# The transpose of the logits one block later, an early tile's products ahead of the count, and a bank of their own for the last tile's products

## The chip, the cores and the metric

One NeuronCore of a Trainium2 chip runs the whole program. The metric is the device time of one execution in microseconds. Before the change it is 875.29 us, the median of three runs (870.75 to 877.05). TensorE is the matrix engine, VectorE (DVE), ScalarE (ACT) and GpSimd (POOL) are the others, and SyncE (SP) issues most transfers.

## The reference

The input is x of 4 x 1024 rows of 256. Everything is float32.

```python
x = layernorm(x + attn_ref(x))          # a decoder layer with linear "flow" attention, see below
x = layernorm(x + ffn_ref(x))           # a router and 8 experts, each row goes to one of them

# attn_ref, heads of 16:
q, k, v = sigmoid(x @ Wq + bq), sigmoid(x @ Wk + bk), x @ Wv + bv
# four normalisations by cumulative sums over the tokens, then
kv  = cumsum(k (x) (v * src_comp))
h   = layernorm(x + (((q * sink_in / normal) . kv) * sink_alloc) @ Wo + bo)
out = layernorm(h + gelu(h @ W1 + b1) @ W2 + b2)

# ffn_ref:
expert = argmax(softmax(x @ router_w.T))
y      = square(relu(x @ expert_fc[expert])) @ expert_proj[expert].T
```

## The kernel before, in words

The 4096 rows are cut into 8 groups of 512 (four chunks of 128). The first half of the program takes the groups through a pipeline. A period works on five groups at once: stage a (projections and the first sums) of one group, p (the rest of the attention) and h (the first half of the FFN) of the group before, b (the second half of the FFN) of the one before that, then c (the third norm, `c_route` turns its rows, `c_logit` makes the router's logits, `c_back` transposes them) and d (`d_count` counts the rows that go to each expert and scatters them to the experts' places in memory). Each engine has its own written list of steps: `PE_FIRST`, `PE_ORDER` (run once a period) and `PE_LAST` for TensorE, and so on. An engine runs its list strictly in order, and each step waits on semaphores for what it reads and for the banks it writes.

The second half multiplies 39 tiles of 128 rows, each with its expert's matrices. For a tile j: `m_turn` transposes the rows into bank pa (L830), `m_rows` on ScalarE copies them to xsT (L1019), `m_up` multiplies with fc into banks ps0 and ps1 (L845), `m_hidden` on ScalarE and `m_square` on VectorE make the square of the relu (L1026, L1566), `m_down` multiplies with pj into bank pc (L855), `m_finish` on VectorE adds and normalises (from L1576), and `m_store` on GpSimd sends the rows out. Tiles 0 to 5 are early ones: they are full by group 4, and `PE_LAST` mixes their steps with the last groups' ones. The other 33 tiles follow in `three_tiles`.

The steps that the change touches in a period: `c_logit` leaves the logits in bank pm (L801), ScalarE copies them to lgT (L1014), `c_back` transposes lgT (L807) and VectorE's `c_choose` reads it in seven small operations (L1471 to L1486). `d_count` (L812, L815) needs that choice. `p_share2` (L583) makes the shares that VectorE turns into qs (L1383), for which the next projection (L545) waits. `h_up` and `h_down` (L735, L747) are blocks of the FFN, eight of each; ScalarE's gelu (L978) stands between them.

Ahead of the second half, SyncE waits for the last h1b (L1160, GpSimd) and then issues, in this order: rows and fc of tiles 0 to 2, all eight pj matrices (L464, 1 MB each), fc of tile 3. `m_down` of tile 0 first fetches its expert's number (L835) and then waits for all eight pj. ScalarE's first `c_row` (L1002, xrow) of a group waits for the scatter of two groups before, as its buffer is that one's source.

The last tile's `m_down` waits, like every one, until VectorE has added the tile before (L1577) from the same bank.

## Time and profile before

| | us |
|---|---|
| median of 3 runs | 875.29 |
| lowest, highest | 870.75, 877.05 |
| the profiled execution's own time | 875.58 |
| its span in the trace | 873.7 |
| TensorE busy | 817.2 (94%) |
| VectorE busy | 582.7 (67%) |
| GpSimd busy | 303.1 (35%) |
| ScalarE busy | 274.0 (31%) |

The span is what the trace covers; the profiled execution's time is 1.9 us longer. Busy shares say how full an engine is over the whole span. A timeline row gives the start of a group of like instructions, its length, and in brackets how long the engine stood before it and what released it. A matmul's end is modelled, so groups that follow without a gap overlap by a tenth or two.

### The profile page before, as it was taken

What the parts mean: (1) busy time and instruction counts of PE and PEld (TensorE: products, weight loads), DVE (VectorE), ACT (ScalarE), POOL (GpSimd) and SP (SyncE); (2) the same over time, 40 slices, a digit from 0 to 9 for tenths busy, and PEclk for the clock granted to TensorE, in tenths of its full rate; (3) what the DMA queues carried; (4) which work ended last, traced back from release to release, by engine and by line L of the source; (5) the groups of instructions that cost most, each with busy time, mean ns of one, the idle gap of its engine ahead of it and who ended that gap; (6) DMA issues with size and microseconds to landing.
All of it is one profiled execution on the core that took longest, in us unless ns stands there. A gap on an engine that the chain in (4) does not pass through costs nothing.

```text
span 873.7 us, 19477 instructions
## 1 busy us (share of the span) xinstructions
PE 817.2 (94%) x6910; PEld 658.4 (75%) x6911; DVE 582.7 (67%) x1359; ACT 274.0 (31%) x550; POOL 303.1 (35%) x425
## 2 busy tenths in 40 slices
PE   7988899999999999999999898789999999999994
PEld 3466677677677678677677676578999999999993
DVE  6978868888888888888888856646344444444442
ACT  2423323434434434434434233332222222222220
POOL 8201413514614614614614734634222222222222
PEclk9979999999999999999999899999999999999998
DMA  8999994101101101000000000985555555555540
GB/s 261 272 324 313 305 304 127 48 2 33 42 2 39 36 2 48 27 2 27 24 2 27 26 1 2 359 287 169 200 177 183 176 180 183 179 184 178 177 137 1
DMA packets 69718, 110.59 MB, mean 127 GB/s; under 512 B 5261, under 2 KB 54287, under 8 KB 69648
## 3 DMA queue, kind: packets, MB, share of 16 engines
q1 hardware_dynamic: 66240, 101.17, 36.8%
q0 software_dynamic: 3408, 8.46, 2.6%
q8 instruction: 47, 0.77, 0.4%
q14 instruction: 23, 0.19, 0.1%
HBM read 66.94 MB, written 43.58 MB: 127 GB/s over the span
## 4 chain that ended last, share of the span: by engine, by line
PE 89%; DVE 5%; ACT 3%; issue 2%; DMA 0%; POOL 0%; POOLq 0%; SPq 0%; DVEq 0%; ACTq 0%
PE bank L845 16%; PE bank L855 15%; PE bank L735 7%; PE bank L767 7%; PE bank L778 7%; PE bank L747 6%; PE bank L545 5%; PE bank L697 4%; PE bank L661 4%; PE bank L713 4%; PE bank L554 2%; PE bank L689 2%; PE bank L583 2%; PE bank L575 2%; DVE cc L1280 1%
## 5 line engine op out<-in xcount | busy, mean ns | idle before, releaser
L1140 POOL TENSOR_TENSOR rstd<-vare,minus_half 128x1 f32<-128x1 f32 x96 | 54.0, 565 | 281.4 <-DVE vare L1405 281.1
L845 PEld LDWEIGHTS bank<-xsT,fc 128*128 128x128 f32 x1248 | 146.7, 194 | 3.4 <-issue 1.7
L845 PE MATMUL bank<-xsT,fc 128*128 128x128 f32 x1248 | 147.6, 278 | 1.2 <-issue 0.7
L1026 ACT ACTIVATE relu<-bank 128x512 f32<-128x512 f32 x78 | 46.5, 597 | 210.6 <-PE bank L845 210.6
L855 PE MATMUL bank<-pj,act 128*128 x416 | 94.2, 380 | 1.1 <-DVE act L1566 1.1
L1396 DVE TENSOR_TENSOR sm<-bank,upto 128x512 f32<-128x512 f32 x128 | 79.4, 683 | 19.9 <-PE bank L661 19.9
L855 PEld LDWEIGHTS bank<-pj,act 128*128 128x128 f32 x416 | 77.2, 191 | 10.5 <-issue 1.2
L1195 POOL TENSOR_TENSOR mrstd<-mvare,minus_half 128x1 f32<-128x1 f32 x39 | 22.1, 567 | 162.3 <-DVE mvare L1584 162.3
L767 PE MATMUL bank<-n1T,w1s 128*128 128x256 f32 x256 | 69.8, 397 | 3.2 <-ACT hT L995 2.2
L735 PE MATMUL bank<-n1T,w1s 128*128 128x256 f32 x256 | 68.1, 389 | 2.9 <-ACT hT L978 2.4
L778 PE MATMUL bank<-w2s,hT 128*128 128x256 f32 x256 | 66.4, 388 | 1.5 <-ACT hT L995 1.3
L1576 DVE COPY token<-xs 128x1 int32<-128x1 int32 x39 | 6.0, 154 | 92.3 <-PE bank L855 92.2
L747 PE MATMUL bank<-w2s,hT 128*128 128x256 f32 x256 | 64.5, 380 | 0.0
L545 PE MATMUL bank<-xT,wqkvo 128*128 128x512 f32 x112 | 53.4, 623 | 6.6 <-DMA xT<-in_xT 4.2
L767 PEld LDWEIGHTS bank<-n1T,w1s 128*128 128x128 f32 x256 | 48.7, 197 | 13.3 <-ACT hT L995 3.1
L1198 POOL DMA_INDIRECT out_rows<-y,token x39 | 40.4, 1036 | 52.2 <-DVE y L1587 50.9
L778 PEld LDWEIGHTS bank<-w2s,hT 128*128 128x128 f32 x256 | 47.2, 193 | 13.3 <-ACT hT L995 7.3
L995 ACT ACTIVATE hT<-bank,b1s 128x256 f32<-128x256 f32 x64 | 30.2, 472 | 84.9 <-PE bank L767 84.9
L735 PEld LDWEIGHTS bank<-n1T,w1s 128*128 128x128 f32 x256 | 45.9, 191 | 14.3 <-ACT hT L978 4.1
L1566 DVE TENSOR_TENSOR act<-bank,relu 128x512 f32<-128x512 f32 x52 | 35.7, 689 | 28.9 <-ACT relu L1026 28.1
L747 PEld LDWEIGHTS bank<-w2s,hT 128*128 128x128 f32 x256 | 47.9, 192 | 6.1 <-ACT hT L978 0.2
L978 ACT ACTIVATE hT<-bank,b1s 128x256 f32<-128x256 f32 x64 | 30.2, 473 | 60.2 <-PE bank L735 60.2
(236 smaller groups left out, 1460.8 us busy)
## 6 DMA issues: line engine op xcount, KB each, us to landing
fc<-in_fc SPq DMA_DIRECT2D x39, 1024.0 KB, 5.0
routed_rows<-empty SPq DMA_DIRECT2D x64, 520.0 KB, 9.0
pj<-in_pj SPq DMA_DIRECT2D x8, 1024.0 KB, 13.5
xs<-routed_rows SPq DMA_DIRECT2D x39, 130.0 KB, 2.0
x<-in_x SPq DMA_DIRECT2D x8, 512.0 KB, 4.0
xT<-in_xT SPq DMA_DIRECT2D x7, 512.0 KB, 5.0
w1s<-in_w SPq DMA_DIRECT2D x1, 1024.0 KB, 5.6
w2s<-in_w SPq DMA_DIRECT2D x1, 1024.0 KB, 10.3
```

Of the source, the lines that this page charges most:

```text
L545: last = nc.tensor.matmul(four[n][:], w[:, k, chunk(m)], xT[:, half, k, :], start=(k == 0), stop=(k == KT - 1))
L735: last = nc.tensor.matmul(pb[:, HALF], w1[:, k, chunk(f)], n1T[:, k, HALF], start=(k == 0), stop=(k == KT - 1), skip_group_check=True)
L747: last = nc.tensor.matmul(po0[:, c * D:c * D + D], hT[:, f % 2, chunk(c)], w2[:, f, :], start=(f == 0 and c == 0), stop=(f == FT - 1), ski ...
L767: last = nc.tensor.matmul(pb[:, REST], w1[:, k, chunk(f)], n1T[:, k, REST], start=(k == 0), stop=(k == KT - 1), skip_group_check=True)
L778: last = nc.tensor.matmul((po0, po1)[c // 2][:, (c % 2) * D:(c % 2) * D + D], hT[:, f % 2, chunk(c)], w2[:, f, :], start=(f == 0 and c % 2 ...
L845: last = nc.tensor.matmul(h_bank[n][:, chunk(f)], fc[:, s, k, chunk(4 * n + f)], xsT[:, k, :], start=(k == 0), stop=(k == KT - 1))
L855: last = nc.tensor.matmul(o_bank[:, 0:D], actT[s][:, f, :], rows, start=(f == 0), stop=(f == FE - 1))
L1026: nc.scalar.activation(relu[:, n], src[:], ACT.Relu).then_inc(M["relu"].sem, 1)
L1140: nc.gpsimd.tensor_tensor(rstd[:, n, c], vare[:, n, c], minus_half[:], ALU.pow)\
L1198: nc.gpsimd.indirect_dma_start(out=out_d, out_offset=bass.IndirectOffsetOnAxis(ap=token[:, s:s + 1], axis=0), in_=y[:, s], in_offset=None, ...
L1396: nc.vector.tensor_tensor(sm[:, n], BANK4[n][:].rearrange("p (h t) -> p h t", h=4), upto[:].unsqueeze(1).broadcast_to([P, 4, P]), ALU.mult ...
L1566: nc.vector.tensor_tensor(actT[s][:, 4 * n:4 * n + 4, :].rearrange("p f t -> p (f t)"), src[:], relu[:, n], ALU.mult).then_inc(M["act"].se ...
```

## The change

Three parts. In every period (`PE_ORDER`) `c_back` stands behind one more `h_down` block. In `PE_LAST`, `m_turn` 0 and 2 stand behind `c_logit` of groups 6 and 7, and `m_up` 0 ahead of `d_count` 6; on ScalarE `m_rows` 2 stands ahead of `m_hidden` 1. The last tile's products go to bank pm instead of pc, without the wait for the tile before, and its `finish` reads pm.

```diff
-    ("p_out", 3), ("h_up", 6), ("h_down", 5), ("c_route", 3), ("h_up", 7), ("c_logit", 0), ("c_back", 0),
-    ("h_down", 6), ("h_down", 7),
+    ("p_out", 3), ("h_up", 6), ("h_down", 5), ("c_route", 3), ("h_up", 7), ("c_logit", 0), ("h_down", 6),
+    ("c_back", 0), ("h_down", 7),
...
-            def down(t, s, own):
+            def down(t, s, own, to=o_bank):
                 j = t * 3 + s
                 M["act"].wait(pe, j, 2)
-                M["res"].wait(pe, j - 1, 1)
+                if to is o_bank:
+                    M["res"].wait(pe, j - 1, 1)
                 for f in range(FE):
                     rows = pj[:, bass.ds(own, 1), f, :].rearrange("p a n -> p (a n)")
-                    last = nc.tensor.matmul(o_bank[:, 0:D], actT[s][:, f, :], rows,
+                    last = nc.tensor.matmul(to[:, 0:D], actT[s][:, f, :], rows,
                                             start=(f == 0), stop=(f == FE - 1))
...
-            down(SLOTS // 3 - 1, 2, three_tiles(SLOTS // 3 - 1, True))
+            down(SLOTS // 3 - 1, 2, three_tiles(SLOTS // 3 - 1, True), pm)
...
-            def finish(t, s):
+            def finish(t, s, made_in=pc):
...
-                nc.vector.tensor_tensor(res[:, s], pc[:, 0:D], xs[:, s, 0:D], ALU.add).then_inc(M["res"].sem, 1)
+                nc.vector.tensor_tensor(res[:, s], made_in[:, 0:D], xs[:, s, 0:D], ALU.add).then_inc(M["res"].sem, 1)
...
-            finish(SLOTS // 3 - 1, 2)
+            finish(SLOTS // 3 - 1, 2, pm)
```

TensorE at a period's end, from the logits to the count (lines up to L850 are the same in both kernels, later ones are one higher in the changed one):

```order
 L735 MATMUL bank<-n1T,w1s 128x256 x2
 L801 MATMUL bank<-xrT,rw 32x128 x8
+L747 MATMUL bank<-w2s,hT 128x256 x2
 L807 MATMUL bank<-ident,lgT 128x128
-L747 MATMUL bank<-w2s,hT 128x256 x4
+L747 MATMUL bank<-w2s,hT 128x256 x2
 L583 MATMUL bank<-spread,of_head 128x512 x4
 L812 MATMUL bank<-onehot,before 128x40
```

Half of the FFN's products (block 6 of `h_down`) moved between the logits and their transpose; nothing else in the period moved.

TensorE in `PE_LAST`, from the rows of group 6 to the first pj product of the early tiles (L794 is `c_route`, L830 `m_turn`, L845 `m_up`, L855 `m_down`; one L835 row fetches the expert's number):

```order
-L794 MATMUL bank<-ident,xrow 128x128 x2
-L830 MATMUL bank<-ident,xs 128x128 x2
-L794 MATMUL bank<-ident,xrow 128x128 x2
+L794 MATMUL bank<-ident,xrow 128x128 x4
 L801 MATMUL bank<-xrT,rw 32x128 x8
+L830 MATMUL bank<-ident,xs 128x128 x2
 L807 MATMUL bank<-ident,lgT 128x128
+L845 MATMUL bank<-xsT,fc 128x128 x16
 L812 MATMUL bank<-onehot,before 128x40
 L815 MATMUL bank<-running,ones 128x32
-L845 MATMUL bank<-xsT,fc 128x128 x16
 L794 MATMUL bank<-ident,xrow 128x128 x2
```

`m_turn` 0 moved behind the logits of group 6, and `m_up` 0 ahead of the count of group 6.

```order
 L794 MATMUL bank<-ident,xrow 128x128 x4
 L845 MATMUL bank<-xsT,fc 128x128 x16
-L830 MATMUL bank<-ident,xs 128x128 x2
 L794 MATMUL bank<-ident,xrow 128x128 x2
 L801 MATMUL bank<-xrT,rw 32x128 x8
+L830 MATMUL bank<-ident,xs 128x128 x2
 L807 MATMUL bank<-ident,lgT 128x128
 L835 TENSOR_LOAD expert
 L835 ISA x2
```

The same for `m_turn` 2 and the logits of group 7; the first pj product still follows the transpose and the fetch.

## Rows read from the trace of the kernel before

**Rows 1.** The page: busy time by engine, and the chain that ended last.

```profile
PE 817.2 (94%) x6910; PEld 658.4 (75%) x6911; DVE 582.7 (67%) x1359; ACT 274.0 (31%) x550; POOL 303.1 (35%) x425
...
PE 89%; DVE 5%; ACT 3%; issue 2%; DMA 0%; POOL 0%; POOLq 0%; SPq 0%; DVEq 0%; ACTq 0%
...
```

**Rows 2.** Waits of TensorE over the span: waiter, released by, total us, times, longest.

```profile
PE bank L807 <- ACT lgT L1014: 3.2, 8, 0.4
...
```

**Rows 3.** Timeline of TensorE at a period's end: start us, us, what [idle before, releaser].

```profile
286.42 0.33 PE L807 MATMUL bank<-ident,lgT 128*128 128x128 f32 x1 [0.40 <-ACT lgT L1014]
...
289.47 0.41 PE L812 MATMUL bank<-onehot,before 128*128 128x40 f32 x2
...
290.47 1.96 PE L545 MATMUL bank<-xT,wqkvo 128*128 128x512 f32 x4 [0.36 <-DVE qs L1383]
...
```

**Rows 4.** Timeline of VectorE at the same place.

```profile
288.13 0.19 DVE L1486 TENSOR_TENSOR running<-pair_sum 128x32 f32<-128x32 f32 x1
289.63 1.29 DVE L1383 TENSOR_TENSOR qs<-bank,qT 128x512 f32<-128x512 f32 x2 [1.30 <-PE bank L583]
...
```

**Rows 5.** Timeline of TensorE from the periods to the expert tiles.

```profile
568.35 5.45 PE L845 MATMUL bank<-xsT,fc 128*128 128x128 f32 x32
...
575.52 0.44 PE L794 MATMUL bank<-ident,xrow 128*128 128x128 f32 x2 [1.28 <-ACT xrow L1002]
...
577.19 3.74 PE L845 MATMUL bank<-xsT,fc 128*128 128x128 f32 x32
...
582.88 0.33 PE L807 MATMUL bank<-ident,lgT 128*128 128x128 f32 x1 [0.40 <-ACT lgT L1014]
584.26 3.72 PE L855 MATMUL bank<-pj,act 128*128 x16 [1.05 <-DVE act L1566]
...
```

**Rows 6.** Timelines of ScalarE and VectorE there.

```profile
565.77 0.38 ACT L1019 ACTIVATE xsT<-bank 128x256 f32<-128x256 f32 x1
569.77 0.60 ACT L1002 ACTIVATE xrow<-r,mean_rstd,rstd 128x256 f32<-128x256 f32 x1 [3.62 <-DMA routed_rows<-xrow,slot]
...
574.46 0.69 DVE L1566 TENSOR_TENSOR act<-bank,relu 128x512 f32<-128x512 f32 x1 [1.26 <-ACT relu L1026]
...
```

**Rows 7.** SyncE's last pj load, and in issues from 572 to 576 its landing (us).

```profile
571.12 2.92 SPq L464 DMA_DIRECT2D pj<-in_pj  x1
...
pj<-in_pj SPq DMA_DIRECT2D x1, 1024.0 KB, 11.8
...
```

**Rows 8.** Transfers from 565 to 566 (SyncE's queue: packets, MB, share) and from 572 to 576.

```profile
q1 hardware_dynamic: 254, 0.25, 71.6%
...
DMA packets 1383, 1.39 MB, mean 348 GB/s; under 512 B 23, under 2 KB 1383, under 8 KB 1383
...
```

**Rows 9.** Windows: stretch, length, busy us of PE, PEld, DVE, ACT, POOL; PEclk, DMA, GB/s.

```profile
484.50:487.20 2.70, 0.67 (x5) 0.22 (x3) 2.67 (x8) 1.85 (x4) 2.70 (x2) 1.00 0.00 0
487.20:494.00 6.80, 6.48 (x18) 4.42 (x22) 6.02 (x25) 0.76 (x3) 5.25 (x6) 0.50 0.11 40
563.00:568.00 5.00, 1.76 (x23) 0.83 (x21) 3.76 (x17) 1.80 (x5) 3.01 (x5) 1.00 1.08 375
569.00:572.00 3.00, 3.00 (x17) 3.00 (x16) 2.58 (x11) 1.12 (x2) 1.05 (x3) 0.52 1.10 355
573.90:576.90 3.00, 0.77 (x6) 0.30 (x3) 1.90 (x5) 2.43 (x6) 0.00 (x0) 1.00 1.10 347
580.90:584.20 3.30, 1.44 (x22) 0.74 (x20) 0.86 (x2) 1.92 (x5) 2.60 (x3) 1.00 1.05 397
...
```

**Rows 10.** Timeline of the last two tiles' products.

```profile
854.66 3.62 PE L855 MATMUL bank<-pj,act 128*128 x16
...
859.19 3.72 PE L855 MATMUL bank<-pj,hT 128*128 x16 [0.91 <-DVE res L1577]
...
```

**Rows 11.** Timelines of ScalarE and GpSimd ahead of the loads' start.

```profile
538.69 0.28 ACT L1014 ACTIVATE lgT<-bank 128x128 f32<-128x128 f32 x1 [1.09 <-PE bank L801]
...
540.71 0.78 POOL L1160 TENSOR_TENSOR h1b<-hg,be1s 128x256 f32<-128x256 f32 x1
...
```

More of the change, by code:

```diff
@@ L170 @@
     ("c_row", 7, 1), ("c_route", 7, 1), ("c_row", 7, 2), ("c_route", 7, 2), ("c_row", 7, 3), ("c_route", 7, 3),
-    ("c_logit", 7, 0), ("m_hidden", 1, 0), ("m_rows", 2, 0), ("m_hidden", 2, 0), ("m_rows", 3, 0), ("m_hidden", 3, 0),
+    ("c_logit", 7, 0), ("m_rows", 2, 0), ("m_hidden", 1, 0), ("m_hidden", 2, 0), ("m_rows", 3, 0), ("m_hidden", 3, 0),
     ("m_rows", 4, 0), ("m_hidden", 4, 0), ("m_rows", 5, 0), ("m_hidden", 5, 0),
```

6 lines of the change are left out of this document (3 added, 3 removed).

## The prediction

> **What bounds the kernel now.** I read the page first. TensorE is busy 94% of the span and makes up 89% of the chain that ended last; VectorE is next with 67% busy [rows 1]. So a microsecond off TensorE's row of work is a microsecond off the kernel, as long as nothing else is due at the same time. The totals of waits then say what TensorE waits for where the diff reaches: the transpose of the logits (L807) waited eight times for the ScalarE copy (L1014), 3.2 us in all [rows 2]. The timelines give three places.
>
> Place one is the end of a period, here 286 to 291. After the logits (L801) TensorE stands for 0.40 us, transposes, and then runs the FFN's products (L747), the shares (L583) and the count (L812) without a gap; before the next projection (L545) it waits 0.36 us for VectorE's L1383 [rows 3]. VectorE runs its choice, seven small operations behind the transpose, to 288.32 and then stands 1.30 us until the shares come [rows 4]. Six periods have this shape.
>
> Place two is the change from the periods to the expert tiles, 562 to 588 [rows 5 to 9]. TensorE waits here for ScalarE, VectorE and, unseen in its own rows, for transfers. ScalarE's xrow of group 7 (569.77) waited 3.6 us for the scatter of group 5 [rows 6], and its relu of the first early tile had only then its turn. The first pj product (L855) begins at 584.26. It needs all eight pj loads; the last is issued at 571.12 and lands 11.8 us later, at 582.9 [rows 7]. Its row names VectorE's act as the releaser [rows 5], but tile 0's act was finished at 575.15 [rows 6]; the one named is tile 1's, which this product does not read. So the product is held by the pj landing, then by its own fetch of the expert's number behind the transpose of 582.88: both are over at about the same time.
>
> Place three is the end: the last tile's products wait from 858.28 to 859.19 for L1577 of the tile before [rows 10].
>
> **The change, step by step.**
>
> *Periods.* In six periods L807 moves behind four products. They need a gelu of the period's FFN block 6, which ScalarE makes ahead of the logits' copy, so they run while L1014 works. The idle 0.40 us goes, and so does part of the pipeline's refill: a group of products behind a wait costs 0.1 us more (3.72 against 3.62) [rows 10]. I take 0.45 us a period; the ends are 0 and 0.55. What it puts at risk: the transpose comes four products (0.86 us) later in the row, less the gap, so VectorE's choice starts 0.4 later and ends at about 288.75. The shares now come 0.45 earlier, and VectorE's L1383 at 289.18 instead of 289.63; the 1.30 us of idle there covers it with 0.4 to spare. The count (L812), 289.47 before and 289.02 now, needs the choice's end: 0.3 to spare. Five periods give 5 x 0.45 = 2.25 us.
>
> The sixth gives TensorE its 0.45 too, but not the kernel. SyncE starts the loads of place two once L1160 of group 7 is written (from 540.71); that needs L968, which stands on ScalarE behind the logits' copy of 538.69 and one gelu [rows 11]. All of it lies ahead of the transpose, so the loads come 2.25 us earlier and not 2.7. Everything below is told in the clock of those loads.
>
> *Place two.* m_turn 0 goes into the 0.40 us behind the logits, and m_up 0 no longer waits for the count: it needs only xsT of tile 0, written from 565.77 to 566.15 [rows 6], so it starts at about 566.3 instead of 568.35 [rows 5]. The count runs after it and nobody waits for it: VectorE takes it up behind sums that wait for ScalarE's xrow of 569.77 (below), when m_up 0 is about done. From there ScalarE sets the pace. That xrow stays at 569.77, because the scatter holds it; then relu twice (1.1), two copies (0.5) and the next xrow (0.6) give a route transpose at 572.7 instead of 575.52. With that lead of 2.8 us m_up 1 begins at 574.35 instead of 577.19 [rows 5]; the fourth xrow comes earlier too, as VectorE's square no longer waits. From m_up 1's start to the end of c_back (583.21) the old row took 6.02 us; less the 0.22 of the turn that moves into the gap, c_back now ends at about 580.15, three microseconds earlier.
>
> Those three microseconds are covered by nothing and bought by nothing, since the pj loads are not there before 582.9. The DMA engines have no room: 348 GB/s from 572 to 576 [rows 8], a share of 1.08 to 1.10 before that [rows 9]. So the last load does not come sooner by itself. The first pj product can start at 583.05. Against that, the scatter of group 6 now overlaps the last loads. It is issued behind the fourth xrow and comes about 1.4 us earlier with it, so its rows can take bandwidth from them. While the scatter of group 5 ran, the loads moved 0.25 MB in a microsecond instead of the 0.35 of the later four [rows 8]. I take 0.3 us (ends 0 and 1.0). Gain at this place: 584.26 - 583.35 = 0.9 us.
>
> *The clock.* TensorE would now be busy 1.3 us of the 5.4 us before that product (what stands between m_up 1 and it). In the trace a stretch with 1.76 us busy of 5.00 was followed by a granted clock near 0.5 (1.2 GHz) and one with 0.67 of 2.70 by half clock for 6.8 us; one with 0.77 of 3.00 and one with 1.44 of 3.30 were not [rows 9]. The new stretch is nearest to the first two. At half clock m_up 0 took 5.45 us against 3.73 [rows 5], 1.7 us more. I take 1.5, as part of the slow time may fall into the wait; ends 0 and 3.4 (half of 6.8). The drop after 569 goes away, but that gain is inside the three microseconds already written off.
>
> The Trainium skill, page "TensorE: Matmul & The Clock Gate", section "HAM oscillation — how this bites in real kernels", has a kernel whose matmuls were thrown back to the slow clock at every wait for a transfer; this speaks against pulling TensorE's work ahead of a transfer it must then wait for. By that rule this place comes to 0.9 - 1.7 = -0.8 us, and by the two stretches of the trace that kept their clock to +0.9.
>
> *The end.* The last products go to a bank of their own and lose the wait for L1577. They can start at the modelled end of the products before (858.28) or slightly ahead of it, instead of at 859.19, and take 3.62 us instead of 3.72 [rows 10]. VectorE's and GpSimd's steps for the tile before are over when the last tile needs them, since these now run beside its products. I take 1.1 us; ends 0.9 (the idle as the row gives it) and 1.2.
>
> *Moved rows of no price.* m_turn 2 behind the logits of group 7 and m_rows 2 ahead of m_hidden 1 on ScalarE (relu of tile 1 begins 0.4 later) both finish in the wait for pj. The late tiles' loads hang on work behind this place and shift with it.
>
> Sum: 2.25 + 0.9 - 1.5 + 1.1 = 2.75 us. The profiled execution took 875.58, which gives 872.8; it lies 0.3 above the median of the three runs, so against that: 875.29 - 2.75 = 872.5 us.
>
> **Rivals.**
>
> *A, the forecast, 0.50:* 872.5.
>
> *B, the clock stays up at the first pj product, 0.25.* The last two stretches above speak for it. The sum is 4.25, the time 871.0.
>
> *C, the periods give nothing, 0.10.* Then some other chain closes a period, VectorE's for instance, the next busiest. Its 1.30 us of idle speaks against it. 0.9 - 1.5 + 1.1 = 0.5: 874.8.
>
> *D, the pj loads are not the gate, 0.08.* Then the product follows the fetch of the expert's number: 580.15 + 1.05 = 581.2, and the sixth period counts. 2.7 + 3.05 + 1.1 = 6.85: 868.4. The act named by the page speaks for it, its owner against.
>
> *E, slower, 0.05.* The logits reach VectorE late and the choice delays the shares' use. This decides where VectorE's idle before L1383 is less than the 0.86 us that its chain loses against TensorE. Then each period grows by 0.86 - 0.45 = 0.41 us, 2.5 in six; with the end's 1.1: 876.7. The row with 1.30 is against it in every period that I read.
>
> 0.02 is left for what none of them names.
>
> **Range and chances.** The three runs lie 6.3 us apart (870.75 to 877.05) without any change, so even a right sum lands a microsecond or two off. The range takes A, B and C whole, reaches D, and stops short of E: 868.4 to 876.0. A difference below 1% (8.75 us) can't be told from none. Faster by more needs below 866.5, beyond D: 0.03. Slower by more: 0.01. Within 1%: 0.96.
>
> **What would show it.** In the timeline of a period's end: no idle before the transpose (L807), and the projection earlier by 0.45 against the shares' old place; the total of waits for the logits' copy near 0 but for groups 6 and 7. At place two: m_up 0 in 3.7 us with the count behind it, c_back well over 2 us ahead of the last pj landing, one idle of some 3 us before the first pj product, and the granted clock after it near 0.5 (A) or at 1 (B). At the end: two tiles' products without a gap and one gap less of 0.9 us. The prediction is wrong if the idle before the shares or the projection grows in the periods, or if the first pj product starts without a wait.

## The result: about 3 us faster, and where they come from

| us | before | after |
|---|---|---|
| median of 21 runs | 873.42 | 870.05 |
| lowest, highest | 870.75, 877.05 | 866.62, 874.34 |
| the profiled execution's own time | 875.58 | 868.75 |
| its span in the trace | 873.7 | 866.9 |

The ratio of the times is 0.9966, with a 95% interval of 0.9952 to 0.9979: 1.8 to 4.2 us faster, no difference at the level of 1%. (Before was run again beside after; its median is now 873.42 where the three first runs gave 875.29. The ratio is an estimate of its own and not the quotient of the two medians, which is 0.9961.)

The busy times on the page of after hardly differ from [rows 1]. TensorE has lost 2.3 us of busy time, and 4.5 us of its idle:

```profile
PE 814.9 (94%) x6910; PEld 655.9 (76%) x6911; DVE 583.2 (67%) x1359; ACT 274.3 (32%) x550; POOL 304.6 (35%) x425
```

TensorE's waits over the span of after (waiter, released by, total us, times, longest). The eight waits for the logits' copy [rows 2] are gone from the list. In their place stands one new wait, of 2.4 us, which no part of the prediction had ("issue" means that the profile names no releaser):

```profile
PE bank L794 <- ACT xrow L1003: 2.9, 3, 1.0
...
PE bank L794 <- issue: 2.4, 1, 2.4
...
```

**The two profiled executions can't be subtracted as they stand.** The spans differ by 6.8 us, twice the measured gain. The shares (L583) that open the first period with a transpose start at 158.28 in before and at 152.73 in after, and no step that was moved stands ahead of them. These 5.55 us are the clock's, as the next lines show. Windows of before, then of after (columns as in [rows 9], of which the PEclk matters here):

```profile
40.00:60.00 20.00, 17.61 (x165) 13.11 (x164) 15.31 (x27) 5.93 (x9) 2.41 (x3) 0.74 1.10 322
60.00:80.00 20.00, 16.36 (x151) 10.95 (x153) 17.79 (x31) 5.59 (x11) 2.22 (x4) 0.91 1.09 316
...
100.00:120.00 20.00, 17.96 (x173) 14.35 (x175) 15.62 (x25) 2.62 (x8) 4.83 (x3) 0.91 1.06 305
```

```profile
40.00:60.00 20.00, 16.82 (x227) 12.38 (x228) 17.82 (x31) 6.32 (x10) 2.93 (x3) 0.91 1.10 312
...
80.00:100.00 20.00, 17.81 (x149) 13.54 (x148) 15.05 (x26) 9.21 (x18) 11.26 (x13) 0.92 1.09 319
```

A granted clock of 0.74 over 20 us means 10.4 us at the lower of the two levels. Before has 10.4 + 3.6 + 3.6 = 17.6 us of it, after 3.6 + 3.2 = 6.8. Work that passes 10.8 us at half clock has lost 5.4 us, which is the difference to 0.2 us (the other windows up to 160 us are at 1.00 in both). All fourteen kernels that were profiled run this part unchanged, and its length goes from 152.7 to 158.3 in them. So I compare **distances between landmarks** that lie on both sides of an edit:

| distance, us | before | after | difference |
|---|---|---|---|
| start to those shares | 158.28 | 152.73 | -5.55 (no edit) |
| five periods, shares (L583) to shares | 324.53 | 322.52 | -2.01 |
| last shares to the logits of group 6 | 82.07 | 81.53 | -0.54 |
| logits of group 6 to the first pj product | 19.38 | 21.76 | +2.38 |
| first pj product to the last tile's products | 274.93 | 273.93 | -1.00 |
| from there to the end of the span | 14.51 | 14.43 | -0.08 |

They add up to -6.8. Without the first row they come to -1.25 us, where the timings have 3.0: in this one execution of after the middle was on the long side (the table of the middles below has 19.95 and 20.22 for the same steps). So a single pair of traces shows how the parts work and roughly what each is worth, and only the 21 runs of either show the sum.

The row of 0.54 is not all the sixth period's. Between the logits of groups 5 and 6, where its transpose stands, it is 26.90 us before (564.88 - 537.98) and 26.50 after (556.78 - 530.28), and 26.49 or 26.50 in nine of the eleven kernels with the periods' part: 0.40 us. The other 0.14 lie in a stretch without an edit. The last shares to the logits of group 6 take from 80.23 to 82.60 us in those eleven kernels.

**Periods.** TensorE, VectorE and GpSimd of after at the end of a period (columns as in [rows 3]):

```profile
216.24 0.27 PE L807 MATMUL bank<-ident,lgT 128*128 128x128 f32 x1
...
217.31 1.14 PE L583 MATMUL bank<-spread,of_head 32*128 32x512 f32 x8
218.55 0.41 PE L812 MATMUL bank<-onehot,before 128*128 128x40 f32 x2
...
219.37 1.10 PE L545 MATMUL bank<-xT,wqkvo 128*128 128x512 f32 x2 [0.19 <-DVE qs L1384]
```

```profile
217.67 0.60 DVE L1484 TENSOR_TENSOR pair_sum<-onehot 128x32 f32<-128x32 f32 x1
218.31 0.19 DVE L1487 TENSOR_TENSOR running<-pair_sum 128x32 f32<-128x32 f32 x1
218.53 1.29 DVE L1384 TENSOR_TENSOR qs<-bank,qT 128x512 f32<-128x512 f32 x2
...
217.48 0.74 POOL L1159 TENSOR_TENSOR hg<-n,g1s 128x256 f32<-128x256 f32 x1 [0.71 <-ACT n L969]
218.30 0.78 POOL L1161 TENSOR_TENSOR h1b<-hg,be1s 128x256 f32<-128x256 f32 x1
```

The transpose has no idle ahead of it. From the shares to the projection it is 2.06 us, against 2.07 before. But VectorE's 1.30 us of idle [rows 4] has not shrunk by the 0.86 of the sum, it has gone altogether: L1384 has no bracket. One small operation of the choice, `pair_sum`, takes 0.60 us where it took 0.19 before. It runs beside GpSimd's product of 128x256 (L1159, 217.48 to 218.22) and ends 0.05 us after it. Before, `pair_sum` was over at 288.10 and that product began at 288.20, 0.07 behind the start of the last operation, `running`.

**The middle.** TensorE of after, from the first tile's products to the first pj product:

```profile
558.36 3.81 PE L845 MATMUL bank<-xsT,fc 128*128 128x128 f32 x32 [0.20 <-ACT xsT L1020]
562.00 0.31 PE L812 MATMUL bank<-onehot,before 128*128 128x40 f32 x2
...
564.95 0.66 PE L794 MATMUL bank<-ident,xrow 128*128 128x128 f32 x2 [2.42 <-issue]
...
566.99 0.69 PE L794 MATMUL bank<-ident,xrow 128*128 128x128 f32 x2 [0.96 <-ACT xrow L1003]
568.64 0.69 PE L794 MATMUL bank<-ident,xrow 128*128 128x128 f32 x2 [0.96 <-ACT xrow L1003]
569.12 6.32 PE L845 MATMUL bank<-xsT,fc 128*128 128x128 f32 x32
...
578.54 3.72 PE L856 MATMUL bank<-pj,act 128*128 x16 [1.05 <-issue]
```

ScalarE and VectorE there:

```profile
562.35 0.60 ACT L1003 ACTIVATE xrow<-r,mean_rstd,rstd 128x256 f32<-128x256 f32 x1 [4.14 <-POOL mean_rstd L1147]
...
563.08 0.48 DVE L1457 SCALAR_TENSOR_TENSOR r<-t,rstd,x 128x256 f32<-128x256 f32 x1 [0.88 <-ACT xrow L1003]
...
564.35 0.19 DVE L1494 TENSOR_TENSOR place<-bank,acc 128x32 f32<-128x32 f32 x1
...
564.69 0.16 DVE L1498 TENSOR_TENSOR acc<-bank,acc 128x8 f32<-128x8 f32 x1
```

m_up 0 (558.36) runs at once and at full clock, 3.81 us where it took 5.45 [rows 5]. The count follows. Then TensorE stands 2.42 us. The step behind the count is the first route of group 7, and its code waits for more than xrow:

```python
ev["xr"].wait(pe, g, c + 1)
...
if g + 2 >= G and c == 0:
    ev["acc"].wait(pe, g - 1, 1)
```

It writes bank pm, from which VectorE still has to read the count (L1494, L1498). VectorE takes that up only behind L1457, which waits for ScalarE's xrow. That one waits for the scatter and for GpSimd's `mean_rstd`, which are over at about the same time: its row names `mean_rstd` here, and the scatter in pool_waits. So somebody does wait for the count. L1498 ends at 564.85 and the transpose starts at 564.95. The page has no releaser for this gap ("issue"); that it is `acc` I read from the code and the 0.10 us. In all eight kernels with the changed middle this transpose starts 0.10 or 0.11 us behind the end of `acc`, and the experiments below move `acc` itself.

Behind the idle the clock is down: the route transposes at 564.95, 566.99 and 568.64 take 0.66 to 0.69 us, where those of before that stood behind a wait took 0.44 [rows 5]. Windows of after:

```profile
562.40:569.10 6.70, 2.36 (x10) 1.48 (x10) 4.38 (x15) 3.64 (x8) 1.87 (x4) 0.64 1.10 352
569.10:575.30 6.20, 6.20 (x35) 6.20 (x34) 0.00 (x0) 0.87 (x2) 4.18 (x6) 0.56 1.09 366
```

TensorE is busy 2.36 us of 6.70, and m_up 1, behind it, takes 6.32 us at a clock of 0.56. In before it took 3.74 [rows 5]. So the slow products have changed places: m_up 0 gave back 1.64 us, m_up 1 lost 2.58.

The pj loads are no gate. The last one is issued at 563.57:

```profile
563.57 2.92 SPq L464 DMA_DIRECT2D pj<-in_pj  x1
```

Of the two loads issued from 559.2 to 563.6 the line's own view says how long they took to land:

```profile
DMA to landing us min/median/max: 11.8/12.5/13.2
```

The last one took the 11.8, as in [rows 7], and landed at 575.4, while the first pj product starts at 578.54, 1.05 us behind the transpose (its fetch of the expert's number).

**The end.** The last two tiles' products of after:

```profile
849.01 3.62 PE L856 MATMUL bank<-pj,act 128*128 x16
852.47 3.62 PE L856 MATMUL bank<-pj,hT 128*128 x16
```

Start to start it is 3.46 us, against 859.19 - 854.66 = 4.53 before [rows 10]: 1.07 us. The distance from the first pj product to the last tile's products says the same over all kernels: 274.93 to 275.20 us in the three without the bank of their own, 273.67 to 274.14 in ten of the eleven with it (best_filled, the eleventh, is told below).

### The profile page after: what moved, and what is told of

It is laid out like the page before. It is cut to its first block, busy times and chain, and to the rows that moved or that the text cites. A ratio compares the mean times of both kernels' runs of the same rounds, so it can differ in the third digit from the quotient of the medians.

```text
span 866.9 us, 19476 instructions
## 1 busy us (share of the span) xinstructions
PE 814.9 (94%) x6910; PEld 655.9 (76%) x6911; DVE 583.2 (67%) x1359; ACT 274.3 (32%) x550; POOL 304.6 (35%) x425
## 4 chain that ended last, share of the span: by engine, by line
PE 90%; DVE 4%; ACT 3%; issue 2%; DMA 0%; POOL 0%; POOLq 0%; SPq 0%; DVEq 0%; ACTq 0%
PE bank L845 16%; PE bank L856 16%; PE bank L767 7%; PE bank L735 7%; PE bank L778 7%; PE bank L747 7%; PE bank L545 5%; PE bank L697 4%; PE bank L713 4%; PE bank L661 4%; PE bank L554 2%; PE bank L689 2%; PE bank L583 2%; PE bank L575 1%; PE bank L830 1%
## 5 line engine op out<-in xcount | busy, mean ns | idle before, releaser
L845 PEld LDWEIGHTS bank<-xsT,fc 128*128 128x128 f32 x1248 | 147.8, 195 | 3.8 <-issue 2.1
L845 PE MATMUL bank<-xsT,fc 128*128 128x128 f32 x1248 | 148.5, 278 | 1.4 <-ACT xsT L1020 0.7
```

The costliest lines, as they stand in the source:

```text
L845: last = nc.tensor.matmul(h_bank[n][:, chunk(f)], fc[:, s, k, chunk(4 * n + f)], xsT[:, k, :], start=(k == 0), stop=(k == KT - 1))
```

## The experiments

Each is timed beside the kernel before; the ratio is to that one, with its 95% interval. That kernel's median beside these runs was 874.5 to 874.7. The ratio is not the quotient of the medians, and where the two differ in sign I say so. The diffs are against the changed kernel and cut to their core. Distances are those of the table above. Two theories stand against each other on the middle: the one on record (pj's landing is the gate, so what is done ahead of it costs and brings nothing but a clock fall), and the new one (three terms: the wait for acc, half clock in one of the two m_up, the fetch). On the periods: the small operations beside GpSimd's products decide whether a period keeps its old length.

### One part at a time

**periods_alone**: only the periods' part.

```diff
-    ("m_turn", 0, 0), ("c_back", 6, 0), ("m_up", 0, 0), ("d_count", 6, 0), ("c_route", 7, 0), ("m_turn", 1, 0),
+    ("c_logit", 6, 0), ("c_back", 6, 0), ("d_count", 6, 0), ("m_up", 0, 0), ("c_route", 7, 0), ("m_turn", 1, 0),
...
-            down(SLOTS // 3 - 1, 2, three_tiles(SLOTS // 3 - 1, True), pm)
+            down(SLOTS // 3 - 1, 2, three_tiles(SLOTS // 3 - 1, True))
```

> The kernel before, with only the transpose of the logits one block later in every period. Both theories of the middle expect the same here, as the part before the expert tiles is alone in it: periods shorter by 0.41 us (in the trace of the changed kernel 65.18 and 64.62 became 64.77 and 64.20), so 5 x 0.41 = 2.1 us off the time, a ratio near 0.9976; 2.5 (0.9972) if the sixth period counts too. If the gain of the whole change had come mostly from the end or the middle, this stays within 1 us of the kernel before.

Measured: 872.78 us, ratio 1.0004 (0.9981 to 1.0028). The idle ahead of the transpose is gone in every period, but the five periods take 323.79 us, only 0.74 less than before; three count rows at period ends wait for `running` (0.68 us each, 2.0 in all). One of these places, GpSimd, VectorE, TensorE:

```profile
219.75 0.73 POOL L1158 TENSOR_TENSOR hg<-n,g1s 128x256 f32<-128x256 f32 x1 [0.72 <-ACT n L968]
220.56 0.72 POOL L1160 TENSOR_TENSOR h1b<-hg,be1s 128x256 f32<-128x256 f32 x1
...
219.93 0.60 DVE L1483 TENSOR_TENSOR pair_sum<-onehot 128x32 f32<-128x32 f32 x1
220.57 0.76 DVE L1486 TENSOR_TENSOR running<-pair_sum 128x32 f32<-128x32 f32 x1
...
221.39 0.41 PE L812 MATMUL bank<-onehot,before 128*128 128x40 f32 x2 [0.68 <-DVE running L1486]
```

Here two operations of the choice are stretched, each beside one of GpSimd's products: pair_sum takes 0.60, running 0.76 instead of 0.19, so the choice ends 0.98 us late and the count waits 0.68. The gain of such a period is given back at once. Forecast were 2.1 us and a ratio of 0.9976, which lies outside the interval. Nor is a sign shown: by the medians it is 1.7 us faster than before, by the ratio 0.4 slower.

**end_alone**: only the last tile's bank.

```diff
-    ("p_out", 3), ("h_up", 6), ("h_down", 5), ("c_route", 3), ("h_up", 7), ("c_logit", 0), ("h_down", 6),
-    ("c_back", 0), ("h_down", 7),
+    ("p_out", 3), ("h_up", 6), ("h_down", 5), ("c_route", 3), ("h_up", 7), ("c_logit", 0), ("c_back", 0),
+    ("h_down", 6), ("h_down", 7),
...
-    ("m_turn", 0, 0), ("c_back", 6, 0), ("m_up", 0, 0), ("d_count", 6, 0), ("c_route", 7, 0), ("m_turn", 1, 0),
+    ("c_logit", 6, 0), ("c_back", 6, 0), ("d_count", 6, 0), ("m_up", 0, 0), ("c_route", 7, 0), ("m_turn", 1, 0),
```

> The kernel before, with only the bank of their own for the last tile's products. Expected: two tiles' products without a gap, span shorter by 1.1 us behind the start of these products, ratio 0.9987. Rival: VectorE's steps for the tile before stand in the way and the last add begins later behind the products than the 0.17 us of before; then less than 0.5 us is left.

Measured: 873.96 us, ratio 1.0 (0.9979 to 1.002). The five periods take 324.53, as before. The last products (848 to 861, TensorE) follow without a gap:

```profile
853.48 3.62 PE L856 MATMUL bank<-pj,act 128*128 x16
856.93 3.62 PE L856 MATMUL bank<-pj,hT 128*128 x16
```

3.45 us start to start, so the trace has the 1.07 of this part; the timing's half width of 1.8 us can't show it.

**middle_alone**: only the middle.

```diff
-    ("p_out", 3), ("h_up", 6), ("h_down", 5), ("c_route", 3), ("h_up", 7), ("c_logit", 0), ("h_down", 6),
-    ("c_back", 0), ("h_down", 7),
+    ("p_out", 3), ("h_up", 6), ("h_down", 5), ("c_route", 3), ("h_up", 7), ("c_logit", 0), ("c_back", 0),
+    ("h_down", 6), ("h_down", 7),
...
-            down(SLOTS // 3 - 1, 2, three_tiles(SLOTS // 3 - 1, True), pm)
+            down(SLOTS // 3 - 1, 2, three_tiles(SLOTS // 3 - 1, True))
```

> The kernel before, with only the moved steps between the periods and the expert tiles (m_turn 0 and 2, m_up 0, m_rows 2). Theory of the prediction: m_up 0 two microseconds earlier, the rest waits for the pj loads, sum -0.6 us (gain 0.9, clock -1.5): ratio near 1.0007. Theory after the trace of the changed kernel: the route transpose of group 7 waits for VectorE's acc of group 6, which stands behind sums that wait for xrow; TensorE stands 2.4 us with no products beside it, the clock falls, m_up 1 takes 6.3 us, and the first pj product comes 0.4 to 2.4 us later against the logits of group 6 than before, without waiting for a transfer: ratio 1.0005 to 1.003. In the profile: the distance from the logits of group 6 (L801) to the first pj product was 19.38 us before and 21.76 in the changed kernel; 18.5 by the prediction without a fall of the clock.

Measured: 874.9 us, ratio 1.0018 (0.9993 to 1.0043). Distance 19.95 us, 0.6 more than before's 19.38. Here both m_up ran slow (5.44 and 5.36 us), and because m_up 0 was slow it covered most of the wait for acc: the route's idle is 0.63 us instead of 2.42.

The three parts by themselves (ratios 1.0004, 1.0000, 1.0018) do not add up to the whole (0.9966). Each has a half width of about 2 us, and all three are measured against the same runs of before, so an error of those counts three times. What the parts are worth is therefore read from the distances in the traces; their own timings do not show it.

**no_middle**: the periods and the end, the middle as before.

```diff
-    ("m_turn", 0, 0), ("c_back", 6, 0), ("m_up", 0, 0), ("d_count", 6, 0), ("c_route", 7, 0), ("m_turn", 1, 0),
-    ("c_route", 7, 1), ("c_route", 7, 2), ("m_up", 1, 0), ("c_route", 7, 3), ("c_logit", 7, 0), ("m_turn", 2, 0),
+    ("c_logit", 6, 0), ("c_back", 6, 0), ("d_count", 6, 0), ("m_up", 0, 0), ("c_route", 7, 0), ("m_turn", 1, 0),
+    ("c_route", 7, 1), ("c_route", 7, 2), ("m_up", 1, 0), ("m_turn", 2, 0), ("c_route", 7, 3), ("c_logit", 7, 0),
...
-    ("c_logit", 7, 0), ("m_rows", 2, 0), ("m_hidden", 1, 0), ("m_hidden", 2, 0), ("m_rows", 3, 0), ("m_hidden", 3, 0),
+    ("c_logit", 7, 0), ("m_hidden", 1, 0), ("m_rows", 2, 0), ("m_hidden", 2, 0), ("m_rows", 3, 0), ("m_hidden", 3, 0),
```

> The changed kernel with the steps between periods and expert tiles in their old order (periods and end as changed). If the middle costs what the trace of the changed kernel shows, this is faster than the changed kernel: 2.5 + 1.1 = 3.6 us off the kernel before, ratio 0.9959. If the middle gains 0.9 or more, it is slower than the changed kernel's 0.9966.

Measured: 870.45 us, ratio 0.9967 (0.9941 to 0.9992), the same as the whole change's 0.9966. The middle's part adds nothing that can be measured within some 2.5 us. The periods are split: two waits of the count for running (1.3 us), five periods in 323.28, a gain of 1.25.

### What holds the middle

**pool_waits**: GpSimd's last product pair of a group waits until VectorE's choice is over.

```diff
+                if c == NC - 1 and g < G - 1:
+                    ev["choose"].wait(pool, g - 2, 7)
```

> The changed kernel, and GpSimd starts the last chunk's L1159 and L1161 of a period only when VectorE's seven operations of the choice are done (a wait on the semaphore that VectorE raises anyway; not in the last period). Theory: in the traces L1483 of the choice took 0.60 us instead of 0.19 whenever GpSimd's product ran beside it, and L1486 0.76 where the second one did; then the count (L812) waits 0.68 us and the period has the old length. Expected: all seven operations 0.19 us, no wait before L812, every period 64.8 or 64.2 us, so at least the 2.0 us that the changed kernel's own trace shows, ratio near 0.9960. Rival: the long operations come from something else on VectorE (its bank shared with TensorE's shares, L583, which run then too); then they stay long and now and then a period keeps its old length.

Measured: 869.15 us, ratio 0.9957 (0.9932 to 0.9983). VectorE and GpSimd at a period's end:

```profile
217.71 0.19 DVE L1486 TENSOR_TENSOR pair_sum<-onehot 128x32 f32<-128x32 f32 x1
217.94 0.19 DVE L1489 TENSOR_TENSOR running<-pair_sum 128x32 f32<-128x32 f32 x1
218.58 1.29 DVE L1386 TENSOR_TENSOR qs<-bank,qT 128x512 f32<-128x512 f32 x2 [0.45 <-PE bank L583]
...
218.31 0.73 POOL L1161 TENSOR_TENSOR hg<-n,g1s 128x256 f32<-128x256 f32 x1 [1.50 <-DVE running L1489]
```

With the product held back by 0.8 us, both small operations take 0.19 again and VectorE's idle is back at 0.45, which is 1.30 - 0.86 to a hundredth. That settles the cause of the stretch: the rival, TensorE's shares (L583), ran here too, from 217.35, and the operations stayed short. No count waits, and five periods take 322.43. The whole change had 322.52 without this wait, so it is an insurance and no gain on that kernel's profile.

The middle is as in the changed kernel, and its distance is 20.22 against the changed kernel's 21.76: m_up 1 took 4.90 instead of 6.32. Two kernels with the same middle differ by 1.5 us in it, by where the clock falls and rises.

**count_taken_early**: VectorE reads the count ahead of the sums that wait for xrow.

```diff
-    ("c_sum3", 7, 2), ("d_count", 6, 0), ("m_square", 0, 0), ("c_sum3", 7, 3), ("m_square", 1, 0), ("m_finish", 0, 0),
+    ("d_count", 6, 0), ("c_sum3", 7, 2), ("m_square", 0, 0), ("c_sum3", 7, 3), ("m_square", 1, 0), ("m_finish", 0, 0),
```

> The changed kernel, with VectorE taking up the count of group 6 (place and acc) one step earlier, ahead of the sums that wait for the first xrow of group 7. Theory: the route transpose of group 7 waits for acc, as it writes the bank that VectorE reads there; so it now starts when xrow is written, 2.0 us earlier, and TensorE's idle before it shrinks from 2.4 to about 0.5 us. The first pj product comes 2 us earlier or more (distance from the logits of group 6 to it: 19.8 or less, against 21.76). Rival (the prediction's own row): nobody waits for the count, the idle of 2.4 us has another cause (the scatter), and nothing changes: 21.8, up to the clock.

Measured: 871.39 us, ratio 0.9951 (0.9926 to 0.9976). TensorE at the route and at the first pj product:

```profile
569.51 0.41 PE L794 MATMUL bank<-ident,xrow 128*128 128x128 f32 x2 [0.63 <-issue]
...
581.78 3.71 PE L856 MATMUL bank<-pj,act 128*128 x16 [1.17 <-DMA pj<-in_pj]
```

The gap falls from 2.42 to 0.63 us, but this trace alone does not show that it is for acc: m_up 0 was slow here (5.21 us, and m_up 1 5.26), and middle_alone has the same 0.63 us behind a slow m_up 0 without this edit. The clean case is best_filled, below. Distance 20.06, where 19.8 or less was expected, and the pj landing is the gate, by a hair.

**filled_waits**: idle places of the middle get products that nobody reads (4, 2 and 2 of 128x256; each makes two rows in the trace).

```diff
+            def fill(n, half, _):
+                ev["r2"].wait(pe, G - 1, NC // 2)
+                for _ in range(n):
+                    nc.tensor.matmul(po0[:, 0:2 * P], ident[:], w2[:, 0, :], start=True, stop=True)
...
-    ("m_turn", 0, 0), ("c_back", 6, 0), ("m_up", 0, 0), ("d_count", 6, 0), ("c_route", 7, 0), ("m_turn", 1, 0),
+    ("m_turn", 0, 0), ("c_back", 6, 0), ("m_up", 0, 0), ("d_count", 6, 0), ("m_fill", 4, 0), ("c_route", 7, 0), ("m_turn", 1, 0),
```

> The changed kernel, with products that nobody reads in TensorE's idle time ahead of the three route transposes of group 7 (4, 2 and 2 products of 128x256 into a bank that is free, 0.43 us each). Theory: the fall of the clock at this place is paid for the idle, so with the idle filled the granted clock stays at 1 and m_up 1 takes 3.7 us instead of 6.3; the waits themselves stay, so the distance from the logits of group 6 to the first pj product is 19.2 us instead of 21.76. Then the pj loads may be what the product waits for. Rival: the clock falls with what else the chip does (transfers at full rate), and m_up 1 stays long.

Measured: 870.06 us, ratio 0.9949 (0.9927 to 0.997). TensorE, and a window of it:

```profile
567.87 3.74 PE L845 MATMUL bank<-xsT,fc 128*128 128x128 f32 x32
...
575.88 3.72 PE L856 MATMUL bank<-pj,act 128*128 x16 [2.21 <-DVE act L1572]
```

```profile
562.00:567.80 5.80, 5.03 (x26) 3.60 (x26) 4.38 (x15) 3.53 (x8) 1.42 (x5) 1.00 1.10 347
```

Busy 5.03 of 5.80 us, TensorE keeps its clock (1.00), and m_up 1 takes 3.74 instead of 6.32. c_back is then over at 573.67 and the product stands 2.21 us for the pj landing (about 575.5). This is the order of events that the prediction had, but without its fall of the clock: the product behind the 2.21 us takes 3.72. And the distance is 19.42, what it was before the change. The 2.3 us won over the changed kernel's 21.76 are nearly all that can be had before the loads are the gate. The Trainium skill, page "TensorE: Matmul & The Clock Gate", section "HAM oscillation — how this bites in real kernels", tells of a kernel whose products started at the slow clock behind every wait; the trace agrees at m_up 1, with 6.32 us behind the idle stretch and 3.74 without it, and not at the first pj product here, which kept the fast clock behind its 2.21 us wait for a transfer.

**fetched_early**: the expert's number of tile 0 is fetched ahead of the last route of group 7.

```diff
-    ("c_route", 7, 1), ("c_route", 7, 2), ("m_up", 1, 0), ("c_route", 7, 3), ("c_logit", 7, 0), ("m_turn", 2, 0),
+    ("c_route", 7, 1), ("c_route", 7, 2), ("m_up", 1, 0), ("m_own", 0, 0), ("c_route", 7, 3), ("c_logit", 7, 0), ("m_turn", 2, 0),
```

> The changed kernel, with the first early tile's expert number fetched behind m_up 1 instead of behind the transpose of group 7's logits. Theory: the 1.05 us in front of the first pj product are this fetch and not the pj loads, which had landed 3 us before in the trace; the product starts right behind the transpose, 1.0 us earlier: distance 20.7 if the clock falls as in the changed kernel's trace. Rival (the prediction): the loads hold the product, and it starts no earlier than the last landing (11.8 us behind the last issue), whatever the fetch does; then 1.05 stays.

Measured: 868.0 us, ratio 0.9932 (0.9907 to 0.9957). TensorE:

```profile
569.76 4.97 PE L845 MATMUL bank<-xsT,fc 128*128 128x128 f32 x32
...
577.01 3.72 PE L856 MATMUL bank<-pj,act 128*128 x16 [0.23 <-issue]
```

The gap ahead of the product falls from 1.05 to 0.23 us, and m_up 1 takes 4.97, near pool_waits' 4.90. Distance 18.82, the shortest of all; the last pj load landed at 576.6, 0.4 before the product. Of the 2.94 us to the changed kernel's 21.76 the edit has 0.82, the shorter gap, as long as pj is not the gate; 1.35 are m_up 1's and the rest the route transposes', by the clock.

### Together

**best**: pool_waits, count_taken_early and fetched_early in one kernel.

```diff
-    ("c_sum3", 7, 2), ("d_count", 6, 0), ("m_square", 0, 0), ("c_sum3", 7, 3), ("m_square", 1, 0), ("m_finish", 0, 0),
+    ("d_count", 6, 0), ("c_sum3", 7, 2), ("m_square", 0, 0), ("c_sum3", 7, 3), ("m_square", 1, 0), ("m_finish", 0, 0),
...
+                if c == NC - 1 and g < G - 1:
+                    ev["choose"].wait(pool, g - 2, 7)
```

> The changed kernel with three of the tried changes together: GpSimd's wait for the choice, the count of group 6 taken up earlier, the first expert number fetched behind m_up 1. Theory: with the wait for acc and the fetch gone the pj landing is the gate (11.8 us behind the last issue, about 18.6 us behind the logits of group 6); distance from these logits to the first pj product 18.8 to 19.4 us, against 21.76 in the changed kernel's trace, so 2.4 to 3 us off that; periods 64.8 and 64.2. Ratio to the kernel before near 0.993. Rival: the clock falls behind the waits that stay (two of about 1 us) and takes 1.7 back: distance up to 20.

Measured: 867.98 us, ratio 0.9948 (0.9924 to 0.9972). Distance 19.05, as expected (18.8 to 19.4): both m_up partly at half clock (5.18, 5.23), 0.63 us of idle ahead of the first route, 0.20 ahead of the pj product.

**best_filled**: the same, with the filler products.

```diff
+    ("m_turn", 0, 0), ("c_back", 6, 0), ("m_up", 0, 0), ("d_count", 6, 0), ("m_fill", 1, 0), ("c_route", 7, 0), ("m_turn", 1, 0),
+    ("m_fill", 2, 0), ("c_route", 7, 1), ("m_fill", 2, 0), ("c_route", 7, 2), ("m_up", 1, 0), ("m_own", 0, 0), ("c_route", 7, 3), ("c_logit", 7, 0), ("m_turn", 2, 0),
```

> As best, with unread products (1, 2 and 2 of 128x256) ahead of the three route transposes of group 7. Theory: the clock stays at 1 through m_up 1, c_back is over by 17 us behind the logits of group 6, and TensorE then waits 2 us for the pj landing: distance 19 us again, so no faster than best where best keeps its clock, since the gate is the transfer. The risk is that the wait for the transfer is now one idle stretch and the clock falls behind it (first pj product and m_up 2 together 1.7 us longer), which would be the fall that the prediction spoke of at this place.

Measured: 869.03 us, ratio 0.9958 (0.9938 to 0.9977). TensorE, and two windows:

```profile
563.20 3.81 PE L845 MATMUL bank<-xsT,fc 128*128 128x128 f32 x32 [0.21 <-ACT xsT L1030]
566.84 0.31 PE L812 MATMUL bank<-onehot,before 128*128 128x40 f32 x2
...
568.01 0.41 PE L794 MATMUL bank<-ident,xrow 128*128 128x128 f32 x2
...
571.67 3.74 PE L845 MATMUL bank<-xsT,fc 128*128 128x128 f32 x32
...
581.40 6.24 PE L856 MATMUL bank<-pj,act 128*128 x16 [3.93 <-DMA pj<-in_pj]
```

```profile
577.40:581.40 4.00, 0.07 (x1) 0.00 (x1) 1.29 (x2) 1.11 (x3) 1.92 (x2) 0.79 1.06 403
581.40:587.60 6.20, 6.20 (x18) 5.08 (x19) 0.00 (x0) 0.00 (x0) 0.00 (x0) 0.59 0.18 67
```

This is the clean test of the wait for acc. m_up 0 ran at full clock (3.81), VectorE took the count early, and the route starts 1.17 us behind the count (568.01 - 566.84). In the four kernels that also had a fast m_up 0 but took the count late it starts 2.80 to 2.95 us behind it (after: 564.95 - 562.00; pool_waits, fetched_early, filled_waits). So the wait is the one for acc, and the late place in VectorE's row costs 1.6 to 1.8 us where m_up 0 is fast.

Further on TensorE is done with everything and stands 3.93 us for pj, and the clock, which falls within that idle (0.79), is near half behind it (0.59): the product takes 6.24 us, 2.5 more. This is the forecast's picture of the first pj product, an idle of three to four microseconds, the landing and the clock fall behind it, in another kernel than the one it was made for. It costs as much as the fall at m_up 1 did: distance 19.78, and 276.20 us from there to the last tile's products instead of 273.93.

**old_middle_fetched**: pool_waits and the early fetch, with the middle of before.

```diff
-    ("c_route", 7, 1), ("c_route", 7, 2), ("m_up", 1, 0), ("c_route", 7, 3), ("c_logit", 7, 0), ("m_turn", 2, 0),
+    ("c_route", 7, 1), ("c_route", 7, 2), ("m_up", 1, 0), ("m_turn", 2, 0), ("m_own", 0, 0), ("c_route", 7, 3), ("c_logit", 7, 0),
...
+                if c == NC - 1 and g < G - 1:
+                    ev["choose"].wait(pool, g - 2, 7)
```

> Periods and end as changed, GpSimd's wait for the choice, the steps of the middle in the old order, and the first expert number fetched behind m_up 1. Theory: in the old order c_back ends within a microsecond of the pj landing, so the fetch alone is what can be won: distance 18.4 to 18.6 us where the trace of the kernel before has 19.38 and the one with the old middle 20.22, and no idle over 0.3 us before the first pj product. If this is as fast as best, the moved steps of the middle are worth nothing even with their new wait removed.

Measured: 869.82 us, ratio 0.9948 (0.9923 to 0.9973). Distance 19.55, where 18.4 to 18.6 was expected; m_up 0 took 6.06 us. The gap ahead of the pj product is 0.19 us. Best's 19.05 is 0.5 us shorter and its ratio the same, so the moved middle is not shown to be worth anything even with its own new waits taken away.

**best_nomid**: pool_waits with the middle of before and nothing else.

```diff
-    ("m_turn", 0, 0), ("c_back", 6, 0), ("m_up", 0, 0), ("d_count", 6, 0), ("c_route", 7, 0), ("m_turn", 1, 0),
+    ("c_logit", 6, 0), ("c_back", 6, 0), ("d_count", 6, 0), ("m_up", 0, 0), ("c_route", 7, 0), ("m_turn", 1, 0),
...
+                if c == NC - 1 and g < G - 1:
+                    ev["choose"].wait(pool, g - 2, 7)
```

> Periods and end as changed, GpSimd's wait for the choice, the steps of the middle in the old order. Expected: all periods short (64.77 and 64.2), as GpSimd's products no longer lie beside the choice, where the same kernel without that wait (no_middle) had three of nine at the old 65.2 and 64.6; distance from the logits of group 6 to the first pj product 19.4 to 20.2 us. Ratio to the kernel before 0.9955 to 0.996.

Measured: 869.39 us, ratio 0.9952 (0.9929 to 0.9975). All five periods are short (322.48) where no_middle, without the wait, had 323.28. Distance 20.64, where 19.4 to 20.2 was expected, with m_up 0 at 6.31 us. Beside pool_waits (0.9957), which differs from it in the middle alone, it is the second pair in which the moved middle makes no measurable difference.

**All the middles together:**

| middle | kernel: distance, us |
|---|---|
| as before | before 19.38, periods_alone 19.39, no_middle 20.22, end_alone 20.63, best_nomid 20.64 |
| as changed | middle_alone 19.95, pool_waits 20.22, after 21.76 |
| changed, one or more waits taken away | fetched_early 18.82, best 19.05, filled_waits 19.42, best_filled 19.78, count_taken_early 20.06 |
| as before, early fetch | old_middle_fetched 19.55 |

Within the first two rows, where the middle's steps are the same, they spread by 1.3 and 1.8 us, which goes with where the clock falls and for how long (m_up 0 from 5.45 to 6.31 us in the first). The means of the first two rows are 20.05 and 20.64: as written, the changed middle costs some 0.6 us, less than the spread, so its sign is not shown. None of the kernels with waits taken away is safely shown faster than the changed one (0.9952 to 0.9979): their ratios are 0.9932 to 0.9958. The lowest, fetched_early (0.9907 to 0.9957), would just stand out if it were the only one; it is the best of several, and best, which has its edit and two more, is at 0.9948.

## Why the prediction was right or wrong

The time (870.05 us, forecast 872.5, range 868.4 to 876.0) fell in the range and within 1%, and the gain is 3.0 us by the ratio, forecast 2.75. Two of the four terms, the periods and the end, are right by their own mechanism. The other two, the middle's, are not: their sum came out near by luck, as the errors in them offset each other.

- **Periods, 5 x 0.45 = 2.25.** Measured 5 x 0.40 = 2.0 (324.53 - 322.52). The mechanism is right: the idle ahead of the transpose is gone. The step behind it, that VectorE's idle "covers it with 0.4 to spare", failed: I gave the choice its old durations and did not ask what GpSimd does 0.4 us later. pair_sum went from 0.19 to 0.60, the spare time to 0. In after `running` ends 0.05 us ahead of the count's start. In periods_alone and no_middle the spare time went below 0 and ate 1.3 and 0.8 us of the 2.0. This is rivals C and E in part: not the whole gain lost, and not the choice's place in the row but its stretching that does it.
- **The sixth period, counted as nothing for the kernel.** The argument was that the loads' start does not come earlier with it. The row did, by 0.40 us, and the last pj issue came 6.79 us behind the logits of group 6 instead of 6.24. So far as forecast. But as pj did not gate the product, the sixth period counts, and its 0.40 us belong in the sum.
- **The middle, +0.9 and the clock, -1.5: -0.6 together.** In the two traces it is -2.38; over all kernels with either middle it is about -0.6, less than their spread. The sum is near, the story is wrong in three places. What held is the first step: m_up 0 begins 1.58 us behind the logits of group 6 instead of 3.47. "The count runs after it and nobody waits for it" is the step that failed: the first route of group 7 waits for acc, 2.42 us, because it writes the bank in which the count lies. I had read the timeline, where m_up 0 hid that wait, and not the waits in the code of the step behind. Second, c_back was to be over at about 580.15 in before's time, 15.3 us behind the logits of group 6; it was over at 577.50, 20.7 behind them, so pj's landing (18.6 behind them) was 3.1 us too early to gate anything. Third, "the drop after 569 goes away, but that gain is inside the three microseconds already written off": the drop did not go away, it moved one m_up on, since TensorE now stood where it used to multiply. The clock fell behind an idle stretch, as forecast for another place, but at m_up 1; at the first pj product, where the 1.5 us were booked, it was up (3.72 us). The sign named for the forecast, one idle of some 3 us ahead of that product, is not in this trace, and by the prediction's own words it is wrong if that product starts without a wait: it had no wait for the landing, only the 1.05 us of its fetch.
- **Rivals of the middle.** D, pj not the gate, came true by its condition, and its price of +3.05 us did not: it took the end of c_back from the same wrong timeline. B, the clock stays up at the first pj product, came true by its words in every kernel but best_filled (3.71 or 3.72 us), but not as it was meant: in each without fillers the clock fell earlier, at one or both m_up.
- **The end, 1.1.** Measured 1.07 in the starts and 1.00 in the distance. Right.
- **Chances.** "Within 1%" had 0.96, and the time fell there. That says little for the terms: executions of one kernel lie 6.3 us apart, and the part of the program ahead of all edits differs by 5.5 us between the two traces.

The rest of the picture is open in one point. Why the count waits at three period ends of periods_alone and two of no_middle, and at none in the changed kernel or in count_taken_early, filled_waits and fetched_early, which have the same periods, is not settled. The two starts, GpSimd's second product and VectorE's running, lie 0.01 us apart in periods_alone (220.56, 220.57), where running took 0.76. In the changed kernel they lie as close (218.30, 218.31), and it took 0.19. A race of that closeness can fall either way. At 30 period ends of six kernels (after, count_taken_early, filled_waits, fetched_early, periods_alone, no_middle) the two start within 0.01 us of each other. At five of them running takes 0.76 or 0.77 us and GpSimd's product 0.72; at the other 25 running takes 0.19 and the product 0.78 or 0.79, so there GpSimd seems to be the one that waited. What decides it is not shown.

## What to carry to other kernels

When a step is moved ahead of another, read the waits of the step that now stands behind the gap, all of them: a wait that was always over (here for acc, hidden before by m_up 0's 5.45 us of products) appears as soon as its cover is moved. When idle on a second engine is the reserve for a shift, ask what the third engine does in the shifted place, since an operation's duration belongs to its neighbours too. And compare two traces by distances between landmarks on both sides of each edit; subtract spans only where the unedited parts agree.

## What the runs showed of the hardware

- **A VectorE operation of 128x32 can be held up by a GpSimd product that it overlaps.** It takes 0.19 us alone, and where it is held 0.60 or 0.76 us, ending 0.05 us after the product (pair_sum 218.27 behind 218.22, running 221.33 behind 221.28). In after two VectorE operations of 128x512 (L1384), which read a bank and one buffer each, run beside GpSimd's L1161 at their usual 1.29 us for both. With the product held back (pool_waits), all of the choice's operations took 0.19. The Trainium skill, page "SBUF — State Buffer", section "Who interferes with whom", says that a VectorE instruction with two inputs from that memory and a GpSimd one that reads it exclude each other, the second to start waiting for the first to end, and that one with a single such input does not contend. The trace agrees on pair_sum (0.60) and on L1384 (1.29); on running it has both outcomes at starts 0.01 us apart, 0.76 with the product at 0.72, and 0.19 with the product at 0.78.
- **The fall of the clock was moved more often than removed.** In fourteen profiles the clock fell in the middle in every kernel but the filled ones, at m_up 0, at m_up 1 or in both, and in one filled kernel behind the pj wait instead. Products of 3.7 us took 4.9 to 6.3 us. In the six kernels with the old order it was m_up 0 alone; in the six unfilled ones with the changed order always m_up 1, and in three of them m_up 0 too, though the steps ahead of it were the same (3.81 in the changed kernel, 5.44 in middle_alone).
- **A fetch of the expert's number right ahead of the product that needs it** leaves a gap of 1.05 us on TensorE where nothing else is late, and one of 0.2 us when the fetch stands earlier in its row.
